# First-layer context copies on ScalarE with broadcast centring and new places, and the experts placed inside the last layered passes

**Profiler page.** The page is one execution under the profiler, slowest core; times in us unless marked ns, Lnnn a source line. Parts: engine busy times, 40 slices in busy tenths (PEclk is TensorE's granted clock), DMA queues, the critical chain, the costliest instruction groups (busy, mean ns, idle before and its releaser), DMA issues.

```text
span 2818.2 us, 45199 instructions
## 1 busy us (share of the span) xinstructions
PE 2503.1 (89%) x16131; PEld 1105.0 (39%) x16138; DVE 2092.2 (74%) x4462; ACT 1820.2 (65%) x3647; POOL 1051.1 (37%) x1322
## 2 busy tenths in 40 slices
PE   6999899998838899999999999999999999997555
PEld 3545454454512233333333333333333333333233
DVE  5778968879647788888888888888888888852133
ACT  3656556555404577777778777887788777883232
POOL 2544535345322334444444444444444444421000
PEclk9999998999858899999999999999999999996677
DMA  2000000000121211221222122212221222100000
GB/s 71 1 1 1 1 1 1 1 34 1 39 58 36 58 53 53 56 60 53 69 56 60 53 69 56 60 53 69 56 60 53 69 56 60 54 22 19 13 0 15
DMA packets 108399, 113.01 MB, mean 40 GB/s; under 512 B 15895, under 2 KB 96909, under 8 KB 107149
## 3 DMA queue, kind: packets, MB, share of 16 engines
q1 hardware_dynamic: 108175, 110.12, 13.7%
HBM read 14.80 MB, written 1.05 MB: 6 GB/s over the span
## 4 chain that ended last, share of the span: by engine, by line
PE 56%; DVE 23%; POOL 6%; issue 6%; SPq 3%; DMA 3%; ACT 3%; DVEq 0%; POOLq 0%; another core or an unknown queue 0%; ACTq 0%
PE psum L863 9%; PE psum L846 6%; DVE A L1326 6%; PE psum L673 5%; PE psum L836 4%; DVE A L1347 4%; PE psum L954 4%; PE psum L773 3%; PE psum L961 3%; PE psum L750 3%; PE psum L741 3%; DVE nm L1200 2%; SPq L578 2%; PE psum L926 2%; PE psum L729 2%
## 5 line engine op out<-in xcount | busy, mean ns | idle before, releaser
L1326 DVE TENSOR_REDUCE A<-psum 128x1 f32<-128x512 f32 x1536 | 1006.1, 685 | 202.4 <-PE psum L846 191.1
L1524 ACT ACTIVATE A<-psum 128x512 f32<-128x512 f32 x1536 | 821.2, 602 | 138.4 <-PE psum L863 79.8
L846 PE MATMUL psum<-A 64*128 64x512 bf16 x1536 | 474.9, 392 | 39.3 <-issue 20.6
L836 PE MATMUL psum<-A 64*128 64x512 bf16 x1536 | 412.7, 387 | 10.7 <-DVE A L1326 6.4
L863 PE MATMUL psum<-A 128*32 128x512 f32 x3072 | 413.2, 610 | 1.0 <-ACT A L1532 0.2
L1658 POOL TENSOR_TENSOR A<-A,rden 128x512 f32<-128x512 f32 x256 | 263.5, 1048 | 364.1 <-DVE rden L1217 364.1
L846 PEld LDWEIGHTS psum<-A 64*128 64x128 bf16 x1536 | 120.2, 95 | 465.2 <-DVE A L1326 388.3
L673 PE MATMUL psum<-ident,A 128*128 128x128 f32 x1280 | 211.9, 294 | 80.9 <-DVE A L1071 38.9
L1471 ACT ACTIVATE A<-psum,nm 128x512 f32<-128x512 f32 x256 | 175.1, 684 | 109.3 <-DVE nm L1203 108.7
L1551 ACT ACTIVATE A<-psum 77x512 f32<-77x512 f32 x384 | 206.3, 592 | 48.1 <-PE psum L917 46.7
L1689 POOL TENSOR_TENSOR A<-A 128x512 f32<-128x512 f32 (+1 forms) x78 | 96.4, 1236 | 346.5 <-DMA A<-A 346.5
(11 more groups left out here) (207 smaller groups left out, 4117.2 us busy)
## 6 DMA issues: line engine op xcount, KB each, us to landing
A<-A SPq DMA_DIRECT2D x456, 128.0 KB, 2.4
A<-A SPq DMA_DIRECT2D x336, 64.0 KB, 2.0
A<-zero SPq DMA_DIRECT2D x60, 128.0 KB, 2.3
wl<-in_wl SPq DMA_DIRECT2D x6, 1024.0 KB, 5.0
A<-A SPq DMA_DIRECT2D x36, 78.0 KB, 2.1
A<-in_nT SPq DMA_DIRECT2D x1, 2304.0 KB, 8.3
A<-in_w SPq DMA_DIRECT2D x2, 512.0 KB, 7.0
A<-in_w SPq DMA_DIRECT2D x1, 1024.0 KB, 6.0
```

Of the source, the lines that this page charges most:

```text
L836: handle.matmul(bank(b), k_st[bt][lo:lo + ROW, h // 2, k * P:(k + 1) * P], q_st[m % 3][lo:lo + ROW, h // 2, :], start=True, stop=True).the ...
L846: handle.matmul(bank(b), q_st[m % 3][lo:lo + ROW, pair, q * P:(q + 1) * P], k_st[bt][lo:lo + ROW, pair, :], start=True, stop=True).then_in ...
L1326: handle.tensor_reduce(nm[:, pair // 4, q, j, pair % 4:pair % 4 + 1], bank(3 + j), AX.X, ALU.max, negate=True).then_inc(mx, 1)
L1524: handle.activation(pT[:, block % 2, i % GROUP, :], bank(ring_of["scores", m, i]), ACT.Exp, scale=HD1 ** -0.5).then_inc(ex, 1)
```

**Timings so far.**

| engine | busy us | share of the span |
|---|---|---|
| TensorE (PE), matmul | 2503.1 | 89% |
| TensorE, weight load (PEld) | 1105.0 | 39% |
| VectorE (DVE) | 2092.2 | 74% |
| ScalarE (ACT) | 1820.2 | 65% |
| GpSimd (POOL) | 1051.1 | 37% |

**Task.**

```python
x = x + cross_attention(ctx, layernorm(x))      # "first layer": 16 heads of 64, keys = 512 latents + 77 context tokens
x = x + bitlinear_ffn(layernorm(x))             # ternary weights, quantized activations, 128 -> 512 -> 128
x = x + six_layers(layernorm(x))                # self-attention, cross-attention, FFN, 16 heads of 8, each with adaptive norm
x = x + experts(layernorm(x))                   # top-1 of 8 experts

def experts(x):                                 # x: tokens x 128
    logits = x @ gate_w.T
    rw, sel = sigmoid(max(logits)), argmax(logits)
    out = 0
    for e in range(8):
        xs = x * (rw * (sel == e))[:, None]
        g, u = xs @ w_gate[e].T, xs @ w_up[e].T     # 64 wide
        out = out + u * silu(g) @ w_down[e].T
    return out
```

**Modification.**

1. In stage 0 the 64 copies of the turned context probabilities (`ctx_turned`) go from VectorE to ScalarE. `centred` (subtract the mean, multiply by the inverse deviation) goes from one two-scalar operation for each of the four token tiles to one subtraction and one multiplication of all four with broadcast operands. The places of stage 0 are new on all engines.
2. The experts become pieces of work (`e_stats`, `e_norm`, `e_turn`, `e_logits`, `e_up`, ...), most of them by token tile q, that tables place as guests ahead of named pieces of the last passes. Pieces not named there run behind the passes, batch by batch. The tables name all pieces of batches 0 and 1, and `e_stats` of batch 2. The sigmoid reads PSUM with the router weight as its scale, VectorE multiplies out of PSUM, GpSimd makes the last product. The gate and up products use banks 3 and 4; batch 3 alternates between 1, 2 and 3, 4. The weights of the experts lie in the place of layer 4's and are loaded during the passes; the result is stored batch by batch.

```diff
         SCALAR0 = {
...
+            "ctx_turned": [36, 39, 61, 65, 76, 80, 106, 108, 120, 122, 137, 140, 158, 160, 182, 188],
...
         VECTOR0 = {
...
-            "ctx_turned": [-13, -10, 6, 9, 26, 29, 43, 51, 63, 66, 84, 86, 105, 113, 121, 127],
...
+        EXPERTS_TENSOR = {
+            ("weigh", 8, 23): [("e_turn", 0, 0)],
+            ("scores", 48, 23): [("e_logits", 0, 0)],
+            ("scores", 56, 23): [("e_up", 0, 0)],
+            ("f2", 0, 21): [("e_up", 1, 0)],
+            ("cross_max", 2, 22): [("e_up", 2, 0)],
...
+            ("f1", 2, 22): [("e_logits", 0, 1)],
+            ("f2", 0, 22): [("e_up", 0, 1)],
+            ("cross_max", 6, 23): [("e_up", 1, 1)],
...
+            ("catt_turn", 0, 23): [("e_down", 0, 1)],
+            ("co", 0, 23): [("e_down", 1, 1)],
+            ("f_turn", 0, 23): [("e_down", 2, 1), ("e_down", 3, 1)],
+        }
+        EXPERTS_SCALAR = {
+            ("exp", 42, 23): [("e_turned", 0, 0)],
+            ("exp", 52, 23): [("e_weight", 0, 0)],
+            ("exp", 56, 23): [("e_sigmoid", 0, 0)],
+            ("exp", 57, 23): [("e_sigmoid", 1, 0)],
+            ("o_out", 3, 23): [("e_sigmoid", 2, 0)],
...
+            ("cross_exp", 9, 23): [("e_sigmoid", 3, 1)],
...
+        EXPERTS_VECTOR = {
...
+            ("x_f", 0, 23): [("e_sum", 0, 1), ("e_stats", 0, 2)],
+        }
...
-        def parts(table, steps):
+        def parts(table, steps, guests=None, all_guests=((),)):
+            seen = set()
...
                 for name, i, back in turn:
                     if 0 <= p - back < steps:
+                        for guest in (guests or {}).get((name, i, p - back), ()):
+                            seen.add(guest)
+                            yield guest[0], guest[1], STEPS - B + guest[2]
                         yield name, i, p - back
+            for bt in range(B):
+                for name, i in all_guests[0 if bt == B - 1 else -1]:
+                    if (name, i, bt) not in seen:
+                        yield name, i, STEPS - B + bt
...
-            for name, i, m in parts(SYNC, STEPS):
+                if name == "experts" and m == STEPS - B:
+                    sp.wait_ge(f2_ps, m)
+                    handle.dma_start(wm, a["wm"]).then_inc(in_wm, 16)
...
-            sp.wait_ge(stage, 12)
-            handle.dma_start(out.rearrange("b (q p) d -> p (b q) d", p=P), x_res[:, :, :]).then_inc(stored, 16)
+            for bt in range(B):
+                sp.wait_ge(e_x, bt + 1)
+                handle.dma_start(out[bt].rearrange("(q p) d -> p q d", p=P), x_res[:, bt * QT:(bt + 1) * QT, :]).then_inc(stored, 16)
...
+            def experts(name, i, bt):          # TensorE
...
+                if name == "e_up":
+                    pe.wait_ge(e_xTa, bt + 1)
+                    bg, bu = up_banks(bt, i)
+                    for b, w, sem_d in ((bg, wgT, e_gd), (bu, wuT, e_ud)):
+                        free(b)
+                        handle.matmul(bank(b), yT[:, i * P:(i + 1) * P], w, start=True, stop=True).then_inc(e_gu, 1)
+                        owner[b] = (sem_d, QT * bt + i + 1)
...
             def centred(src, dst, chain, n, rows):
-                for q in range(n):
-                    t = handle.tensor_scalar(dst[0:rows, q, :], src[0:rows, q, :], mv[0:rows, q, 0:1], rs[0:rows, q:q + 1],
-                                             ALU.subtract, ALU.mult)
-                return t
+                src, dst = src[0:rows, 0:n, :], dst[0:rows, 0:n, :]
+                handle.tensor_tensor(dst, src, mv[0:rows, 0:n, 0:1].to_broadcast([rows, n, D]), ALU.subtract).then_inc(own.next(), 1)
+                after_own()
+                return handle.tensor_tensor(dst, dst, rs[0:rows, 0:n].unsqueeze(2).to_broadcast([rows, n, D]), ALU.mult)
...
+                if name == "e_mul":            # VectorE
+                    bg, bu = up_banks(bt, i)
...
+                    handle.tensor_tensor(eu[:, i, :].rearrange("p (e i) -> p e i", e=E), bank(bu).rearrange("p (e i) -> p e i", e=E),
+                                         oh[:, i, :].unsqueeze(2).to_broadcast([P, E, I]), ALU.mult).then_inc(e_ud, 1)
+                    dve.wait_ge(e_s, QT * bt + i + 1)
+                    handle.scalar_tensor_tensor(eg[:, i, :], bank(bg), top[:, 1, i:i + 1], es[:, i, :], ALU.mult, ALU.mult).then_inc(e_gd, 1)
...
+                if name == "ctx_turned":       # ScalarE
...
+                    handle.activation(pT0[0:C, u % 2, j, QT, :], psum[0:C, 4, :], ACT.Copy).then_inc(tc_a, 1)
...
+                if name == "e_sigmoid":        # ScalarE
...
+                    handle.activation(es[:, i, :], bank(up_banks(bt, i)[0]), ACT.Sigmoid, scale=top[:, 1, i:i + 1]).then_inc(e_s, 1)
...
+                if name == "e_mul2" and m >= STEPS - B:     # GpSimd
...
+                    handle.tensor_tensor(es[:, i, :], eg[:, i, :], eu[:, i, :], ALU.mult).then_inc(e_h, 1)
```

More of the change, by code:

```diff
@@ L248, in build, with up_banks, turn_bank, down_bank @@
         rank = wm[:, 1544:1552]
[L249 to L255, removed]
+        EG, EU, ES, EH = 6144, 8192, 0, 10240
+        eg = A0[:, EG:EG + QT * E * I].rearrange("p (q f) -> p q f", q=QT)
+        eu = A0[:, EU:EU + QT * E * I].rearrange("p (q f) -> p q f", q=QT)
+        es = A0[:, ES:ES + QT * E * I].rearrange("p (q f) -> p q f", q=QT)
+        ehT = A0[:, EH:EH + FC * S].rearrange("p (c t) -> p c t", c=FC)
+        yT = A0[:, A_LAST:A_LAST + S]
+        lg = A0[:, A_LAST + 512:A_LAST + 544].rearrange("p (q e) -> p q e", q=QT)
+        oh = A0[:, A_LAST + 544:A_LAST + 576].rearrange("p (q e) -> p q e", q=QT)
+        top = A0[:, A_LAST + 576:A_LAST + 592].rearrange("p (k q) -> p k q", k=4)
+        DONE_ROWS = STEPS - B + 3
+        def up_banks(bt, q):
+            return (1, 2) if bt == B - 1 and q % 2 else (3, 4)
+        def turn_bank(bt, q):
+            return 5 + q % 2 if bt == B - 1 else 3 + q % 2
+        def down_bank(bt):
+            return 7 if bt == B - 1 else 3
         def x1(m):
@@ new lines, in build @@
+            "ctx_scores": [-35, -30, 6, 16, 31, 40, 56, 60, 85, 88, 109, 112, 134, 137, 161, 165],
+            "out": [225, 226, 227, 228],
+            "ctx_turn": [13, 19, 45, 50, 66, 69, 99, 102, 121, 124, 143, 147, 171, 174, 204, 211],
+                        "scores": [-29, -22, -17, -9, 17, 20, 25, 27, 41, 44, 48, 55, 61, 62, 74, 86, 87, 93, 97, 101, 113, 114, 125, 128, 135, 138,
+                146, 152, 162, 166, 180, 185],
+            "project_q": [-48, -20, 21, 34, 75, 91, 126, 150],
@@ L318, in build @@
+            "project_k": [-40, -2, 24, 37, 80, 95, 129, 153],
+            "b_turn": 262,
+            "b_up": [265, 279, 287, 289],
+            "b_turn2": [332, 333],
+            "b_down": 335,
+            "z_turn": -76,
+            "project_v": [-59, -58, -53, -52, -44, -43, -41, -39, -33, -28],
+            "zc_turn": -57,
         }
         SCALAR0 = {
-                        "exp": [9, 10, 11, 12, 15, 16, 18, 20, 25, 26, 27, 28, 30, 31, 35, 39, 44, 45, 47, 48, 52, 55, 56, 58, 62, 63, 65, 66, 70,
@@ L336, in build @@
+            "weighed": [54, 83, 105, 127, 147, 174, 187, 193],
+            "q_out": [-4, 20, 42, 53, 87, 97, 125, 143],
+            "b_scale": 205,
+            "b_turned": 221,
+            "b_relu": [223, 233, 240, 241],
+            "b_square": 243,
+            "b_scale2": 253,
+            "b_turned2": [275, 276],
         }
         VECTOR0 = {
[L338 to L344, removed]
@@ new lines, in build @@
+                90, 99, 103, 106, 109],
+                        "divide": [-37, -34, -31, -28, -16, -14, -10, -8, -1, 2, 5, 8, 13, 19, 22, 28, 30, 34, 38, 45, 50, 54, 60, 61, 67, 70, 74,
+                81, 88, 93, 96, 100],
+            "ctx_max": [-47, -42, -26, -21, -11, -5, 4, 7, 23, 25, 40, 44, 59, 62, 80, 83],
+            "ctx_stats": -125,
+            "x_norm": 293,
+            "b_affine": 157,
+            "b_square2": 159,
+            "b_max": 170,
+            "b_levels": 178,
+            "b_round": 180,
@@ L369, in build @@
+            "b_clip": 182,
+            "lat_norm": -92,
+            "b_out": 187,
+            "lat_stats2": -88,
+            "x_stats": 196,
+            "lat_norm2": -81,
+            "lat_kv": -75,
+            "ctx_norm": -64,
+            "v_out": [-63, -57, -52, -50, -45],
+            "ctx_kv": -62,
+            "lat_stats": -199,
+            "x_out": 115,
+            "b_stats": 116,
+            "b_norm": 120,
+            "b_square": 122,
+            "b_quant": 132,
         }
         POOL0 = {
-                        "divide": [28, 29, 30, 31, 32, 33, 34, 35, 38, 39, 40, 42, 43, 44, 45, 47, 48, 49, 50, 51, 52, 53, 54, 55, 57, 58, 60, 61,
@@ L381, in build @@
+            "ctx_power": 3,
+            "ctx_divide": [41, 53, 61, 75, 84, 92, 103, 112],
+            "lat_power2": 10,
+            "b_power": [124, 125, 149],
+            "x_power": 224,
+            "b_weight": 152,
         }
@@ new lines, in build @@
```

(161 more changed lines are left out.)

266 lines of the change are left out of this document (97 added, 169 removed).

**Effect.** The edit saved 2.7% of the run time.

The changed kernel takes 2748.54 us, the median of four runs (2744.08 to 2754.10), against 2827.21 us before. The ratio is 0.9726, with a 95% interval of 0.9707 to 0.9744: 2.7% faster, 78 us. The forecast was 2742 us, in a range of 2705 to 2785 us.

The account below looks back on a forecast made before the run. The prediction took TensorE to set the first layer's pace and the experts' serial tail as the larger term: 2827 less 90 (tail), plus 25 (guests), less 20 (first layer), about 2742 us, range 2705 to 2785 us.

Parts of the forecast that it names:

- The tail, forecast 90 us shorter: Behind the layered passes: two expert batches leave, the transfer goes, the rest is pipelined, the store shrinks; about 90 us less.
- two batches at 34.6 us (69): Tail: batches 0 and 1 of the experts move into the passes, taking 69 us out at 34.6 us each.
- the wait for the weights: Start of the tail: the transfer of the experts' weights no longer costs time there, 4 us gained.
- 8 us from each batch that stayed: Tail: the two expert batches left there are pipelined by token tile, gaining an estimated 8 us each.
- 1 us from a smaller store: End of the tail: the final store is a quarter as large, gaining 1 us.
- The guests, forecast to give 25 us back: Experts' pieces placed in the passes: they fit TensorE's idle time but cost 25 us of the gain.
- in-order queues and table loads: Reason given for the guests' 25 us: they sit in in-order queues, and sigmoids between exponentials bring table loads.
- Stage 0, forecast 20 us: First layer: copies moved off VectorE, broadcast centring and new places gain 20 us, off by as much either way.
- TensorE's 75 us of idle time between 210 and 800 us: First layer: the change doesn't shorten TensorE's work and can only fill part of this idle 75 us.
- The way to the other side, forecast at 2850 us: Strongest case for a slower kernel: first-layer waits and guests holding up the passes give 2850 us; slower had chance 0.04.
- 25 us in each of four batches: Slower case, first layer: new places make TensorE wait for ScalarE's copies, 25 us in every batch.
- 60 us from the guests: Slower case, last two passes: the guests hold them up by 60 us.

**Why the prediction was right.**

The main cause of the outcome is that two of the four expert batches run inside the last three passes and no longer behind them. With the same code and empty guest tables the kernel took 2792.96 us; with the guests it takes 2748.54 us, and that is 44 of the 78 us. The tail, which is what follows the last sum of the last pass, goes from 126.1 to 58.1 us by that, and the last three passes go from 189.9 to 214.3 us: 68 us out, 24 us back. The rest of the 78 us is the new stage 0 (alone on the kernel before, it gave 13 us, between 9 and 18) and the new form of the experts without any guest (a tail of 126.1 us instead of 148.6, less 5.6 us by which pass 20, counted from 0, was longer in that run).

Point by point:

- **The tail, forecast 90 us shorter: 90.5 us.** The forecast took two batches at 34.6 us (69), the wait for the weights (4), 8 us from each batch that stayed, and 1 us from a smaller store. The sum came out, the parts less so, and that they made up for each other is luck. Batch 3 gained 9.6 us (24.5 instead of 34.1). Its gate and up products with the work on them took 11.4 us where batch 2 needed 16.9, since they alternate between two pairs of banks: batch 2 has one pair, and TensorE stood still three times for 1.4 to 1.5 us until VectorE had emptied a bank; the products alone took 11.2 us in batch 2, half of them at the lower clock, and 9.6 in batch 3. Batch 3's end took 4.6 us instead of 8.7, with transposes and last products in banks of their own and interleaved with the gate and up products, which only batch 3 has. Neither difference was run by itself. Batch 2 took 30.2 us behind the pass; with the statistics in the tail as well, batches in its form took 31 to 35 us, only 1.5 to 2.3 less than the old ones. So the two batches did not gain 8 us each from being pipelined by token tile, but 3 to 4 us (batch 2, whose statistics had gone into the passes as well) and 10 us (batch 3). The store gained 2.9 us (5.6 to 2.7), not 1.
- **The guests, forecast to give 25 us back: 24.0 us in the last three passes.** The size came out in this trace; with the same guests and the old stage 0 it was 17 us, at a higher granted clock in passes 22 and 23 (0.82 and 0.81 instead of 0.76 and 0.69). The reason named was too narrow. The forecast blamed in-order queues and table loads. With plain copies in place of the sigmoids the three passes took 207.9 us, 6.4 less. With the gate and up products cut to a quarter of their columns they took 202.2 us, 12.1 less. So TensorE's own guest products cost about as much as the loads or more (by the medians of the times, 22 us less with the short products, of which 10.6 lie in the tail, and 11 us less without sigmoids), though TensorE was idle for 45.5 of these 190 us before. Idle time there is waiting along one chain of dependent steps, and a guest in front of the next step lengthens it: in pass 23 three groups of guest products stand on that chain with 3.2, 3.5 and 3.7 us. Some 6 us are not accounted for, if the two effects don't overlap. TensorE's other guest work, 12.0 us (156.5 us busy with the short products, 144.5 without guests), could hold them; that was not tried.
- **The wait for the weights, forecast to go (4 us): it moved.** The tail lost its wait of 4.5 us, and pass 20, which has no other guest, became 5.3 us longer: the transfer of 776 KB went out just ahead of a row transfer that TensorE waits for. Issued 30 us later in the same pass, it cost nothing there (69.99 us, as before). No term of the sum had this.
- **Stage 0, forecast 20 us: 10 us in the two traces, 13 us when timed alone.** The term was mis-sized. The forecast took TensorE's 75 us of idle time between 210 and 800 us as what could be filled; but the last 47 us of that stretch lie behind the last sum of the first layer's attention, where no context copy is left, and hold 28 us of the idle time. From 220 us up to there TensorE was idle for 45.7 of 533 us; with VectorE busy 30 us less, it was idle 9.6 us less. Centring with broadcast operands took 34.1 us in all against 35.3: VectorE's 30 us are the context copies (32.5 us in that stretch, 43.4 us over the whole stage), hardly the centring. What the new places gave beside the copies was not tried.
- The two errors in the traces, 10 us too much for stage 0 and 5 us missing for the transfer, point the same way. They don't add up to the difference of 6 us between forecast and median, because the profiled execution before was 7 us faster than the median of its kernel.
- The way to the other side, forecast at 2850 us, didn't happen. Its terms, 25 us in each of four batches and 60 us from the guests, make 2897 us with the 90 us of the tail taken off (2827 + 100 + 60 - 90), not 2850. TensorE's matmuls stood idle for the context copies 4.1 us in all after the change, and 6.4 us before it.

The chain of waits shows what the products cost in a pass, and what they cost when the clock is up (start us, us, what; L1153 are the gate and up products of one token tile, L1748 the sigmoid with its table load, L1564 the product that reads it):

```profile
2635.89 3.52 PE psum L1153 x4
...
2642.77 3.71 PE psum L1153 x4
...
2649.95 1.28 ACT L1748
2651.24 0.70 ACT A L1748
2651.96 0.76 DVE A L1564
...
2694.13 3.63 PE psum L1153 x4
...
2704.28 2.00 PE psum L1153 x4
...
2728.13 7.85 PE psum L1153 x12
```

The same four instructions take 3.5 to 3.7 us here in pass 23 and at the start of the tail, and 2.00 us later in the tail; batch 3 has twelve of them in one piece. The busy time by stretch has the granted clock, third number from the end, for one of the long groups and one of the short ones:

```profile
2642.70:2646.50 3.80, 3.80 (x6) 1.26 (x5) 0.00 (x0) 0.82 (x2) 0.00 (x0) 0.50 0.00 0
...
2704.30:2706.30 2.00, 1.96 (x4) 0.65 (x4) 0.00 (x1) 0.69 (x1) 1.27 (x1) 1.00 0.00 0
```

0.50 is the lower of the two levels, 1.2 GHz, and 1.00 the upper, 2.4 GHz. TensorE has long idle times in pass 23 (it is busy 49.7 of 66.2 us with the guests, 35.0 of 56.4 without). So a guest product can cost nearly twice its time just where there is room for it: of the eight groups inside the passes four took 3.2 to 3.8 us and four 1.9 to 2.0. The Trainium skill, "TensorE: Matmul & The Clock Gate", Part 1, says that the lower clock is the default and that activity releases the upper one. The trace agrees: without guests the granted clock was 1.00 in pass 21, where TensorE was busy 62.3 of 66.0 us, and 0.60 and 0.61 in the two passes behind it, where it was busy 47.2 of 67.5 and 35.0 of 56.4 us.

The sigmoids that stand alone between exponentials bring table loads: without them 7 loads are left of 18. The Trainium skill, "ScalarE: Activation LUTs", Table sets, has the rule to batch activations by table set and not by function. No run here batches them; that the lone ones cost time agrees with it, as the three passes fell by 6.4 us with copies in their place.

**What to carry to other kernels.**

Work that runs behind a pipeline is worth moving into its drain, but count what it takes there at the drain's clock and on its chain: here 68 us left the tail and 24 us came back. Before such a price is taken from one trace, compare the granted clock of the stretch: the same guests cost 17 us in another execution. To size what a relief of one engine can give, take the idle time of the engine that sets the pace from the steady stretch alone, not from a window that holds the drain as well. A transfer that is hidden from one wait goes somewhere into the queue: look at which short transfer is issued right behind it, and issue the long one where the queue has nothing urgent.

**What the runs showed of the hardware that was not expected.**

- A transfer of 776 KB issued ahead of a transfer of 128 KB on the same queue put the latter's landing from a median of 2.4 us to 5.5 us. The Trainium skill, "DMA: Bandwidth & Descriptors", Issuing engines are not separate DMA queues, says that transfers issued from different engines run on the same 16 engines and interleave. Both transfers here come from SyncE, so the trace shows only that two transfers of one issuer delay each other.
- Executions of the same stage 0 differed by up to 7 us at the same mark (1052.2 and 1059.4 us); the four runs of one of these kernels, the changed one with the old stage 0, spread over 14 us (2754.96 to 2769.17). In that kernel the shorter a run, the higher its mean granted clock (0.951, 0.949, 0.946, 0.944). Which causes which stays open.
- With guests the granted clock of the stretch that took them in was higher: 0.82 instead of 0.74 over passes 21 to 23.
